# Gamma and beta of the angle stage's normalisation, computed on GpSimd instead of VectorE

## The edit

GpSimd, between its transfers of columns 4 and 5, multiplies the normed rows of the chunk three behind by gamma and then adds beta, and raises a new semaphore `scaled` after each. VectorE no longer has these two operations; in column 4 it waits for both and does the positive part and residual as before. GpSimd waits for gamma and beta to be loaded before its first round.

```diff
--- before.py
+++ after.py
@@ -2400,6 +2400,7 @@
         node_in = ring("node_in", RING)
         rec_in, got_in, own_in, edge_in = ring("rec_in", UB), ring("got_in", RING), ring("own_in", UB), ring("edge_in", RING)
         kept, put_out = ring("kept", UB), ring("put_out", RING)
+        scaled = sem("scaled")
         w_in, turned, copied, made, v_out = [sem(x) for x in ("w_in", "turned", "copied", "made", "v_out")]
         exp_in, exped, scored, passed = [sem(x) for x in ("exp_in", "exped", "scored", "passed")]
         coef_done, state_done, reduced, share_done, beside_done, begun = [
@@ -2458,7 +2459,7 @@
                     i, r = c.slot(UB), c.slot(RING)
                     if c.there:
                         wait(pool, rec_in[i], (c.use(UB) + 1) * 16, passed)
-                    done = Chunk(k, t, u, -6)
+                    done, normed = Chunk(k, t, u, -6), Chunk(k, t, u, -3)
                     if done.there:
                         wait(pool, node_in[done.slot(RING)], (done.use(RING) + 1) * 16, passed)
                         wait(pool, second.applied, done.count(1, 1), passed)
@@ -2468,10 +2469,19 @@
                             wait(pool, turned, c.count(J, j + 1 - 2 * J), passed)
                             pool.indirect_dma_start(xs[:, r, j, :], None, table,
                                                     bass.IndirectOffsetOnAxis(ap=rec[:, i, SRC, j : j + 1], axis=0)).then_inc(got_in[r], 16)
+                        if normed.there and j in (4, 5):
+                            v = e[:, normed.slot(RING)]
+                            if j == 4:
+                                pool.wait_ge(first.applied, normed.count(1, 1))
+                                pool.tensor_tensor(v, v, every(k.ln_g), ALU.mult).then_inc(scaled, 1)
+                            else:
+                                pool.wait_ge(scaled, normed.count(2, 1))
+                                pool.tensor_tensor(v, v, every(k.ln_b), ALU.add).then_inc(scaled, 1)
                         if done.there:
                             pool.indirect_dma_start(k.out, bass.IndirectOffsetOnAxis(ap=nodes[:, done.slot(RING), j : j + 1], axis=0),
                                                     o[:, done.slot(RING), j, :], None).then_inc(put_out[done.slot(RING)], 16)
 
+                pool.wait_ge(w_in, 16 * len(w_loads))
                 walk(k, pool, one, AHEAD, 6)
                 for u in range(RING):
                     pool.wait_ge(put_out[u], k.NB // RING * 16 * J)
@@ -2658,14 +2668,10 @@
                             stats.end()
                         v4 = e[:, c4.slot(RING)]
                         if c4.there:
-                            if j == 1:
+                            if j == 4:
                                 affine.at(c4)
-                                dve.wait_ge(first.applied, c4.count(1, 1))
-                                affine(dve.tensor_tensor(v4, v4, every(k.ln_g), ALU.mult))
-                            if j == 3:
-                                affine(dve.tensor_tensor(v4, v4, every(k.ln_b), ALU.add))
-                            if j == 4:
                                 dve.wait_ge(doubled, c4.count(1, 1))
+                                dve.wait_ge(scaled, c4.count(2, 2))
                                 affine(dve.scalar_tensor_tensor(v4, v4, 0.0, own[:, c4.slot(UB)], ALU.max, ALU.add))
                                 dve.nop().then_inc(resid, 1)
                             if j == 5:
```

## What the kernel has to compute

```python
def _L3_gnn_ref(edge_state, lg_edge_index, angle_emb, ...):
    q, k, v = edge_state @ Wq + bq, edge_state @ Wk + bk, edge_state @ Wv + bv   # per head
    e = angle_emb @ We
    ...                       # softmax over the edges of a node, weighted sum: out
    x_r = edge_state @ Wskip + bskip
    beta = sigmoid(concatenate([out, x_r, out - x_r]) @ Wbeta)
    out = beta * x_r + (1.0 - beta) * out
    mu = mean(out, axis=-1)
    var = mean(square(out - mu), axis=-1)
    out = (out - mu) / sqrt(var + 1e-05) * ln_gamma + ln_beta
    return edge_state + relu(out)
x = _layernorm(x + _L3_gnn_ref(x, edge_index, edge_attr_128, ...))
```

## Baseline

| | before |
|---|---|
| time, median of 3 (lowest to highest) | 7994.64 us (7989.77 to 7997.89) |
| the profiled execution: time, span | 8009.41 us, 8007.7 us |
| VectorE (DVE) busy over the span | 6150.3 us, 77% |
| TensorE (PE) | 5147.7 us, 64% |
| GpSimd (POOL) | 4950.8 us, 62% |
| ScalarE (ACT) | 4809.9 us, 60% |

### One profiled run, no edit

One profiled execution on the slowest core, in us unless ns is written; L12 is line 12 of the kernel. 1 busy time (PEld: TensorE's weight loads), 2 busy tenths in 40 slices (PEclk: granted clock), 3 DMA queues, 4 the chain that ended last, 5 costly groups with the idle time before them and its releaser, 6 DMA issues. The chain is left out here.

```text
span 8007.7 us, 134106 instructions
## 1 busy us (share of the span) xinstructions
PE 5147.7 (64%) x27083; PEld 3715.6 (46%) x27083; DVE 6150.3 (77%) x29318; ACT 4809.9 (60%) x13748; POOL 4950.8 (62%) x4939
## 2 busy tenths in 40 slices
PE   5012333338888768888577777765995677767771
PEld 2012222226666546666354555544654555555551
DVE  9816777748888858888588888885776868888886
ACT  0005888847777747777466666663554656666663
POOL 7776777737777467777375555515764445555553
PEclk8555555569999979999789999987998988898895
DMA  3334665524444334444243333434656833333331
GB/s 97 101 104 97 136 131 126 130 79 152 155 152 154 136 101 156 155 155 155 90 131 128 131 130 130 132 111 137 205 192 222 281 133 111 109 114 104 115 114 33
DMA packets 493442, 1065.42 MB, mean 133 GB/s; under 512 B 230701, under 2 KB 235896, under 8 KB 492658
## 3 DMA queue, kind: packets, MB, share of 16 engines
q1 hardware_dynamic: 341362, 775.06, 29.7%
q0 software_dynamic: 151424, 284.20, 13.4%
HBM read 559.18 MB, written 500.53 MB: 132 GB/s over the span
## 5 line engine op out<-in xcount | busy, mean ns | idle before, releaser
L1656 POOL DMA_INDIRECT xs<-tab,rec x1176 | 1169.6, 995 | 670.7 <-DVE cA L1801 306.9
L1658 POOL DMA_INDIRECT xd<-tab,rec x1176 | 1159.7, 986 | 358.7 <-issue 352.9
L1742 ACT ACTIVATE z<-p_a 128x512 f32<-128x512 f32 x1176 | 697.7, 593 | 553.1 <-PE p_a L1594 546.4
L1736 ACT ACTIVATE st<-xs,cb 128x128 f32<-128x128 f32 x2352 | 804.8, 392 | 203.0 <-DVEq L1850 203.0
L1594 PE MATMUL p_a<-ident,st 128*128 128x128 f32 x2352 | 508.9, 300 | 481.2 <-DVE st L1812 477.2
L1812 DVE SCALAR_TENSOR_TENSOR st<-st,cg 128x128 f32<-128x128 f32 x2352 | 723.3, 348 | 79.5 <-DVE norm L709 50.3
L1687 PE MATMUL p_a<-w_all,xt 128*128 128x256 f32 x2352 | 753.5, 404 | 19.2 <-ACT xt L1727 18.8
L1690 PE MATMUL p_y<-w_all,xt 128*128 128x258 f32 x2352 | 761.8, 407 | 0.5 <-ACT xt L1727 0.5
L2469 POOL DMA_INDIRECT xs<-res,rec x392 | 423.0, 1079 | 510.1 <-PE p_t L2490 325.5
L1801 DVE CUSTOM_DVE_ANT_0 junk<-p_y,xs 128x129 f32<-128x129 f32 x2352 | 583.0, 285 | 116.3 <-PE p_y L1690 114.9
L1594 PEld LDWEIGHTS p_a<-ident,st 128*128 128x128 f32 x2352 | 288.1, 147 | 822.1 <-DVE st L1812 760.7
(11 more groups left out here) (745 smaller groups left out, 16633.5 us busy)
## 6 DMA issues: line engine op xcount, KB each, us to landing
states<-st SPq DMA_DIRECT2D x168, 910.0 KB
own<-tab SPq DMA_DIRECT2D x168, 448.0 KB
tab<-o SPq DMA_DIRECT2D x168, 448.0 KB
runs<-run SPq DMA_DIRECT2D x112, 448.0 KB, 2.8
tab<-out SPq DMA_DIRECT2D x112, 448.0 KB
x<-tab SPq DMA_DIRECT2D x112, 448.0 KB
angles<-st SPq DMA_DIRECT2D x56, 532.0 KB, 2.8
xsrc<-got SPq DMA_DIRECT2D x56, 448.0 KB
```

The lines of the kernel that those rows point to most:

```text
L1656: pool.indirect_dma_start(xs[:, i, j, 0:D], None, table, bass.IndirectOffsetOnAxis(ap=rec[:, i, SRC, j : j + 1], axis=0)).then_inc(got_in[ ...
L1658: pool.indirect_dma_start(xd[:, i, j, :], None, table, bass.IndirectOffsetOnAxis(ap=rec[:, i, PLACE, j : j + 1], axis=0)).then_inc(got_in[ ...
L1736: ins = act.activation(state_of(r, j)[:, h, :], xs[:, c.slot(UB), j, 0:D], ACT.Copy, scale=co.b[:, c.slot(2), h, j : j + 1])
L1742: act.activation(z[:, c.slot(RING), j, :], p_a[two(c, j)][:], ACT.Copy).then_inc(st_copied, 1)
```

## On the chip

The edit cost 1.5% of the run time.

The changed kernel takes 8115.69 us (median of 8 runs, 8111.55 to 8126.82) against 7995.55 us before (8 runs): 1.0152 times as long, 95% interval 1.0141 to 1.0163. It is 120 us slower, 2.14 us in each of the 56 chunks, and above the range that I gave.

A forecast was written before the change was run, and what follows sets the result against it. The prediction took VectorE to set the pace of the angle stage. +162 us held by GpSimd's operations, -143 us saved, less a little for statistics, made about +10 us: 8003 us, between 7925 and 8065.

The forecast's parts named there:

- VectorE sets the pace of the angle stage: Angle stage: VectorE works 167 of 200 us; TensorE (140) and ScalarE (125) wait for it, GpSimd (116) has room.
- What leaves VectorE: Angle stage: two 128x896 operations off VectorE in each of 56 chunks, about 1.27 us each, 143 us in all.
- it would fit into its idle time: Angle stage: GpSimd's added 4 us a chunk fit its idle time, such as 8.41 us before one transfer.
- VectorE would not wait for the values: Angle stage: VectorE asks for GpSimd's result a chunk later, so nobody waits for the value itself.
- The step that failed: Angle stage: GpSimd's operations hold VectorE off, two costing about 2.9 us a chunk, 162 us in all.
- free start: Angle stage: the first 0.4 to 0.5 us of each GpSimd operation, during which VectorE would not be held off.
- the saving: Angle stage: time gained by taking two operations from VectorE, 2.55 us a chunk, 143 us in all.
- the allowance for the statistics: Angle stage: a little taken off +162 - 143 where VectorE happens to be in statistics, leaving about +10 us.

## Looking back

### Why the prediction was wrong

The mechanism was right and a size was off: the price of one GpSimd operation on VectorE.

- VectorE sets the pace of the angle stage: right. With neither engine doing gamma and beta, the kernel takes 119.6 us less than before.
- What leaves VectorE was put at 1.27 us an operation, 143 us in all. It is 1.07 us and 119.6 us, the busy time of the two (1.08 us each). The wait of some 0.25 us behind each, which I had counted in, mostly moved: after the change the softmax operation that comes ahead in the column (L1431) ends with such a wait of 0.22 us before the same follower. The two waits make 27 us in 56 chunks (0.26 and 0.23 us), but without the two operations VectorE's idle time in the stage fell by 6 us only, from 285 to 279. 23 us of the miss.
- GpSimd would take 1.9 us for an operation, and it would fit into its idle time: the fit is right, it still idles 5.87 us before one transfer where it idled 8.41 us. The duration is 2.09 us in the median; 0.19 us for each of 112 operations is 21 us of the miss in the next step.
- VectorE would not wait for the values: right. It idles 1.6 us before the operation that asks for them, in 49 chunks. And with gamma and beta left on VectorE, and GpSimd doing operations of the same size on a tile that nobody reads, the kernel is 216 us slower than before.
- **The step that failed:** VectorE would be held for all but the first 0.4 to 0.5 us of a GpSimd operation, less where it is in its statistics: 1.45 us each, 162 us in all. It is 2.14 us each, 240 us in all, more than the GpSimd operation itself lasts (2.09 us). There is no free start. The held operation began 0.06 to 0.54 us before GpSimd's in all 54 cases of an 800 us stretch, and went on until it had ended. The statistics, which do run through, helped little: none of the 54 was a statistics operation, and 25 were the small copy right behind them.

The main cause of the 120 us is this hold: in each chunk VectorE gives up 2.14 us of work and stands still 4.30 us (120.45 us of holds in 28 chunks of the trace). The difference, 2.16 us, times 56 is 121 us; the measured difference is 120.1 us. VectorE's idle time in the stage did not grow (285 us before, 279 us after), so it is not a wait for GpSimd or for TensorE. That most of the hold comes with GpSimd reading SBUF is what a pair of runs says, with gamma and beta left on VectorE: with two-input operations beside it the kernel was 216 us slower than before, with fills of a tile for about as long, which read nothing, 52 us. The kind of operation changed with the reading. With only the multiply moved, the kernel was 68.6 us slower.

The free start came from an earlier stage of the kernel before, where the one large GpSimd operation, a copy, stands beside a predicated copy of VectorE of usually 305 ns (busy us, mean ns):

```profile
L2332 POOL COPY h<-o 128x896 f32<-128x896 f32 x56 | 54.2, 968 | 2.7 <-ACT o L783 1.9
...
L2362 DVE COPY_PREDICATED h<-mask,h 128x128 f32<-128x128 int32 x391 | 154.0, 394 | 34.8 <-DVE norm L768 22.3 <-DVE h L2362 0.7
```

I took the longest case, 0.75 us held of 0.98, and carried its share over: 0.23 us free of 0.98 became 0.4 to 0.5 of 1.9. The free start is real in that stage. By the means, 391 x (394 - 305) ns / 56 = 0.62 us of 0.97 is held, and beside 55 of the 56 copies there is one held operation, which began 0.03 to 0.32 us after the copy. What failed is to carry it over to the angle stage, where the held operation begins ahead of GpSimd's.

The forecast was 8003 us. Of the 113 us to the measured time, 78 are the hold (240 against 162 us; 21 of them the longer GpSimd operation, 57 the free start that was not there and the little by which the hold outlasts GpSimd's operation), 23 the saving (143 against 120 us), and the other 12 are mainly the allowance for the statistics.

### What to carry to other kernels

An operation moved from VectorE to GpSimd is not gone from VectorE when it reads SBUF and VectorE works mostly on two SBUF tiles or on copies: here 1.07 us moved came back as 2.14 us. Count for each such move the full duration on GpSimd, or a little more, as VectorE's time, and gain only where that duration is the shorter one, where VectorE idles, or where it runs statistics. Before the move, look for small VectorE operations whose most is far over their median beside GpSimd's work, and read the held time from the start of the held one to its end. A free start seen in one stage need not be there in another.

### What the runs showed of the hardware

- The hold reaches back ahead of the GpSimd operation's record. In one chunk of the kernel after, VectorE's addition began at 7194.43 and would have ended at 7194.72 by its usual 0.29 us, 0.19 us before GpSimd's multiply began at 7194.91; it was held nevertheless, to 7197.17. With idle GpSimd work in the kernel before, an operation of seven numbers with nothing in progress ahead of it began at 7051.02, usually takes 0.17 us, and was held by a GpSimd operation that began at 7051.65.
- Where it reaches back, GpSimd's operation stands right behind a transfer that GpSimd issues (until 7194.89 in the first case). In the run with fills, between 6600 and 7900 us, 92 fills come right behind a transfer: 50 of them have a held VectorE operation, and in 46 this would have ended by its usual duration before the fill's record begins. Of the 184 fills behind another fill only 5 have one, and none of those began more than 0.01 us before the fill. So the transfer ahead seems to matter; why was not tried.
- The Trainium skill, page "SBUF — State Buffer", section "Who interferes with whom", says, of a VectorE operation in a two-port mode, that whoever issues first gets the pair of ports for the whole instruction and the other blocks. In the kernel after, the copy of seven numbers has the earlier start in its record (7199.37, GpSimd's addition 7199.48) and is the one that is held. As records can start before the operation gets to work, this does not refute the page's rule; it shows that the order of the starts in the records does not tell which of the two is held.
- GpSimd's two-input operation on 128x896 took 2.09 us, in place of VectorE's 1.08 us. The Trainium skill, page "GPSIMD Engine Reference", section "3.1 Elementwise — side-by-side cycle accounting", has 4497 ns for an addition of two inputs of 2048 elements; in proportion that is 1.97 us for 896, an estimate, and the trace is 6% above.
- Statistics of VectorE (one input) ran beside GpSimd's reading operation at their usual 1.44 and 0.58 us; the copy of seven numbers behind them was held.
- Fills by GpSimd, which read nothing, still cost 52 us: a one-input operation of VectorE (L707, seven numbers a partition) went from a mean of 210 to 552 ns, while two-input ones of the same size stayed at 167 ns.
